# Quantising the first 512 feed-forward tokens by token quarters, and interleaving the first two gate/up units

**Profile.** One profiled execution on the slowest core, in us unless ns is written; L12 is line 12 of the kernel. 1 busy time (PEld: TensorE's weight loads), 2 busy tenths in 40 slices (PEclk: granted clock), 3 DMA queues, 4 the chain that ended last, 5 costly groups with the idle time before them and its releaser, 6 DMA issues.

```text
span 214.0 us, 3705 instructions
## 1 busy us (share of the span) xinstructions
PE 204.4 (95%) x1409; PEld 170.0 (79%) x1409; DVE 160.4 (75%) x335; ACT 113.2 (53%) x187; POOL 98.9 (46%) x111
## 2 busy tenths in 40 slices
PE   6999999999999999999999999999999799998894
PEld 3699888799999999999999999999989444433221
DVE  1635477987679578597696886958677889988995
ACT  3496645651246626173281541906328679865960
POOL 1046605422002609049287393794952044771880
PEclk9999999999999999999999999999999999999999
DMA  6999501920000000000101001000000000000028
GB/s 139 357 396 373 210 0 43 318 75 0 3 0 0 3 0 0 3 2 1 36 3 25 9 2 37 3 17 14 3 0 0 5 0 0 2 3 0 0 98 294
DMA packets 12322, 13.22 MB, mean 62 GB/s; under 512 B 3985, under 2 KB 9361, under 8 KB 12305
## 3 DMA queue, kind: packets, MB, share of 16 engines
q1 hardware_dynamic: 12160, 12.98, 18.4%
q10 hardware_dynamic: 144, 0.01, 0.1%
HBM read 10.17 MB, written 2.10 MB: 57 GB/s over the span
## 4 chain that ended last, share of the span: by engine, by line
PE 75%; DVE 18%; ACT 3%; issue 1%; DMA 1%; DVEq 0%; ACTq 0%
PE ps L1108 53%; PE ps L1416 9%; DVE hi L981 3%; PE ps L1092 3%; PE ps L1269 2%; DVE x1T L971 2%; PE ps L1321 2%; DVE hmax L933 2%; DMA x1T<-in_mix_turned 1%; DVE downT L779 1%; PE ps L1234 1%; PE ps L1143 1%; PE ps L1149 1%; PE ps L1240 1%; PE ps L1173 1%
## 5 line engine op out<-in xcount | busy, mean ns | idle before, releaser
L518 ACT ACTIVATE prob<-prob 128x512 f32<-128x512 f32 x32 | 19.8, 620 | 35.4 <-DVE prob L802 35.4
L1108 PE MATMUL ps<-xh,x1h 128*128 128x256 f32 x128 | 36.8, 288 | 0.0
L1056 POOL TENSOR_TENSOR ptl<-prob,pth 128x512 fp32r<-128x512 f32 x16 | 20.3, 1298 | 35.4 <-ACT pth L434 35.4
L1108 PE MATMUL ps<-xh,x1l 128*128 128x256 f32 x128 | 36.1, 282 | 0.0
L1108 PE MATMUL ps<-xl,x1h 128*128 128x256 f32 x128 | 36.1, 282 | 0.0
L1108 PE MATMUL ps<-vh,ptl 128*128 128x258 f32 x112 | 31.6, 283 | 0.0
L779 DVE TENSOR_REDUCE downT<-ps 128x256 f32<-128x1024 f32 x16 | 19.4, 1215 | 10.4 <-PE ps L1108 10.4
L1108 PEld LDWEIGHTS ps<-xl,x1h 128*128 128x128 f32 x128 | 24.4, 191 | 0.1
L1108 PEld LDWEIGHTS ps<-xh,x1h 128*128 128x128 f32 x128 | 24.4, 190 | 0.1
L1056 POOL TENSOR_TENSOR ptl<-prob,xh 128x512 fp32r<-128x512 f32 x13 | 16.5, 1304 | 17.2 <-ACT xh L434 17.2
L1108 PEld LDWEIGHTS ps<-xh,x1l 128*128 128x128 f32 x128 | 24.4, 191 | 0.0
(11 more groups left out here) (216 smaller groups left out, 567.6 us busy)
## 6 DMA issues: line engine op xcount, KB each, us to landing
xTs<-in_x_turned SPq DMA_DIRECT2D x4, 512.0 KB, 9.5
result<-x1T SPq DMA_DIRECT2D x7, 256.0 KB, 2.1
xn<-in_x SPq DMA_DIRECT2D x4, 256.0 KB, 6.1
xn<-in_x SPq DMA_DIRECT2D x2, 512.0 KB, 8.0
wdn<-in_L_ffn_w_down SPq DMA_DIRECT2D x1, 704.0 KB, 6.5
wgn<-in_L_ffn_w_gate SPq DMA_DIRECT2D x1, 640.0 KB, 4.4
wun<-in_L_ffn_w_up SPq DMA_DIRECT2D x1, 640.0 KB, 5.4
a<-in_L_ffn_aux_weight SPq DMA_DIRECT2D x2, 256.0 KB, 6.4
```

Of the source, the lines that this page charges most:

```text
L518: act.activation(prob[:, 2 * k:2 * k + 2, :], prob[:, 2 * k:2 * k + 2, :], ACT.Exp, scale=ATT_SCALE).then_inc(p_ready, 1)
L1056: pool.tensor_tensor(ptl[:, g % 2, 2 * k:2 * k + 2, :], prob[:, 2 * k:2 * k + 2, :], pth[g % 2][:, 2 * k:2 * k + 2, :].bitcast(F32), ALU.s ...
L1108: last = pe.matmul(dst, a, b, start=(n == 0), stop=(n == len(passes) - 1))
```

**Timings so far.**

| | before |
|---|---|
| time, median of 3 runs | 216.19 us (216.13 to 216.32) |
| profiled execution | 215.8 us, span in the profile 214.0 us |
| mean granted TensorE clock | 0.999 of full speed |
| busy over the span: TensorE matmul, VectorE, ScalarE, GpSimd | 95%, 75%, 53%, 46% |

**Task.**

```python
def _act_fake_quant(x, clip_factor):
    scale = jax.nn.sigmoid(clip_factor) * jnp.max(jnp.abs(x)) / QMAX
    return jnp.clip(_ste_round(x / scale), -QMAX - 1.0, QMAX) * scale
...
x1 = x + tanh(linear(mix(x)))                  # first layer
t = attention(cond, x1)                        # second layer
xq = _act_fake_quant(t, clip_x[0])             # one scale for all of t
gate = jnp.einsum('bsh,ih->bsi', xq, _weight_fake_quant(w_gate))
up = jnp.einsum('bsh,ih->bsi', xq, _weight_fake_quant(w_up))
h = _act_fake_quant(jax.nn.silu(gate) * up, clip_down[0])   # one scale for all of h
return x1 + jnp.einsum('bsi,hi->bsh', h, _weight_fake_quant(w_down))
```

**Modification.** The first 512 tokens are now split by tokens: VectorE rounds and widens both feature pieces of tokens 0 to 255, ScalarE those of tokens 256 to 511. TensorE does the first half of unit 0 in two groups of matmuls of 256 columns, the first waiting for VectorE alone, the second for ScalarE alone. The order of the first two units was (unit 0: half 0, half 1), (unit 1: both gates, both ups); it becomes half 0 of units 0 and 1, then half 1 of both, each with gate before up. Silu and multiplication of unit 1 are done by halves too, in the same order, so two semaphores count further. ScalarE's rounding of piece (2, 0) moves behind the four half silus, and VectorE's rounding of (3, 0) behind the four half multiplications. `silus(u)` and `multiplied(u)` follow the new counts.

```diff
+        def silus(u):
+            return u + 3
+        def quarter(t, k):
+            return t[:, :, k * D:(k + 1) * D]
...
 # ScalarE
-            act.activation(x_piece(xi, 0, 1), x_piece(outT, 0, 1), ACT.Copy, scale=col("ix")).then_inc(xi_act, 1)
+            act.activation(quarter(xi, 1), quarter(outT, 1), ACT.Copy, scale=col("ix")).then_inc(xi_act, 1)
             act.wait_ge(xi_act, 1)
-            copy(x_piece(xq, 0, 1), x_piece(xi, 0, 1), xq_act)
+            copy(quarter(xq, 1), quarter(xi, 1), xq_act)
             act.wait_ge(xi_dve, 2)
             copy(x_piece(xq, 1, 0), x_piece(xi, 1, 0), xq_act)
-            act.activation(x_piece(xi, 2, 0), x_piece(outT, 2, 0), ACT.Copy, scale=col("ix")).then_inc(xi_act, 1)
...
-            for u in range(NU):
-                if u == 0:
-                    for a in range(2):
-                        act.wait_ge(gate_ps, (1, sums(0))[a])
-                        silu(0, slice(a * HALF, (a + 1) * HALF))
-                    continue
+            for m, (a, u) in enumerate((a, u) for a in range(2) for u in range(2)):
+                act.wait_ge(gate_ps, m + 1)
+                silu(u, slice(a * HALF, (a + 1) * HALF))
+            act.activation(x_piece(xi, 2, 0), x_piece(outT, 2, 0), ACT.Copy, scale=col("ix")).then_inc(xi_act, 1)
+            for u in range(2, NU):
                 act.wait_ge(gate_ps, sums(u))
...
 # VectorE
-            x_round(0, 0)
-            x_widen(0, 0, 1)
+            dve.tensor_scalar(quarter(xi, 0), quarter(outT, 0), col("ix"), None, ALU.mult).then_inc(xi_dve, 1)
+            dve.wait_ge(xi_dve, 1)
+            dve.tensor_copy(quarter(xq, 0), quarter(xi, 0)).then_inc(xq_dve, 1)
             x_round(1, 0)
             x_round(1, 1)
...
             x_round(2, 1)
-            x_round(3, 0)
...
-            for a in range(2):
-                dve.wait_ge(sil_ready, a + 1)
-                dve.wait_ge(up_ps, (1, sums(0))[a])
-                multiply(0, slice(a * HALF, (a + 1) * HALF))
+            for m, (a, u) in enumerate((a, u) for a in range(2) for u in range(2)):
+                dve.wait_ge(sil_ready, m + 1)
+                dve.wait_ge(up_ps, m + 1)
+                multiply(u, slice(a * HALF, (a + 1) * HALF))
+            x_round(3, 0)
             x_round(3, 1)
-            unit(1)
             hidden_max(0, 2)
             unit(3)
...
 # TensorE
-            for a in range(2):
+            for k in range(2):
+                pe.wait_ge((xq_dve, xq_act)[k], 1)
+                s = slice(k * D, (k + 1) * D)
                 for g in range(2):
-                    ffn_half(0, g, a)
-            for g in range(2):
-                for a in range(2):
-                    ffn_half(1, g, a)
+                    for c in range(DC):
+                        last = pe.matmul(ps[:, 2 * g, s], (gateT, upT)[g][:, c, 0:P], xq[:, c, s], start=(c == 0),
+                                         stop=(c == DC - 1))
+                    if k == 1:
+                        last.then_inc(up_ps if g else gate_ps, 1)
+            for u, a in ((1, 0), (0, 1), (1, 1)):
+                for g in range(2):
+                    ffn_half(u, g, a)
             def gate(u):
-                pe.wait_ge(sil_ready, u)
+                pe.wait_ge(sil_ready, silus(u - 2))
```

More of the change, by code:

```diff
@@ L356, in multiplied @@
             pool_has_it = u in POOL_UNITS
-            return hid_pool if pool_has_it else hid_dve, units_upto(u, pool_has_it) + (not pool_has_it)
+            return hid_pool if pool_has_it else hid_dve, units_upto(u, pool_has_it) + 2 * (not pool_has_it)
         block = ctx.enter_context(nc.Block())
@@ L937, in unit @@
             def unit(u):
-                dve.wait_ge(sil_ready, u + 2)
+                dve.wait_ge(sil_ready, silus(u))
                 dve.wait_ge(up_ps, sums(u))
                 multiply(u)
-            for a in range(2):
-                dve.wait_ge(sil_ready, a + 1)
-                dve.wait_ge(up_ps, (1, sums(0))[a])
-                multiply(0, slice(a * HALF, (a + 1) * HALF))
+            for m, (a, u) in enumerate((a, u) for a in range(2) for u in range(2)):
[3 more added lines that the diff above has]
+            x_round(3, 0)
             x_round(3, 1)
-            unit(1)
             hidden_max(0, 2)
@@ L1075, in _ @@
             for m, u in enumerate(POOL_UNITS):
-                pool.wait_ge(sil_ready, u + 2)
+                pool.wait_ge(sil_ready, silus(u))
                 pool.wait_ge(upc_ready, m + 1)
@@ L1450, in _ @@
                     ffn_half(u, 1, a)
-            pe.wait_ge(sil_ready, NU + 1)
+            pe.wait_ge(sil_ready, silus(NU - 1))
             pe.wait_ge(upc_ready, len(POOL_UNITS))
```

**After the run.** About level: a run takes 0.4% less time than it did.

The changed kernel took 215.66 us (median of 22 runs, 214.43 to 216.61), the kernel before 216.5 us in the same comparison (215.59 to 218.16): a ratio of 0.996, 95% interval 0.9944 to 0.9976. The ratios are not those of the two medians, and differ from them by 0.1 to 0.2% in some runs. The profiled execution took 215.64 us, its span is 213.8 us.

The account below looks back on a forecast made before the run. TensorE's unbroken 19.53 us run of gate and up matmuls was taken to set the end; 0.43 us earlier less 0.02 for the access pattern gave 216.19 - 0.41 = 215.78 us, range 215.45 to 216.2.

Parts of the forecast that it names:

- The main cause: At TensorE's first gate matmul: starting on VectorE's quarter at about 170.5 instead of 170.95 us shortens the run by 0.43 us.
- The price of the small matmuls: In TensorE's first half of unit 0: four matmuls of 256 columns take about 0.43 us, estimated by halving.
- The 0.02 us that I took off for the quarter's access pattern: At the token quarter: its two-piece access pattern costs 0.02 us of the gain.
- It had no gaps to close: In TensorE's 19.53 us run of gate and up matmuls: no gaps, so the gain is 0.43 us and not more.
- Nothing after it should give this back: After the early start: silus, delayed roundings (about 0.7 us left) and VectorE (0.15 us more work, 0.43 idle) lose nothing.
- The way to a slower time: At unit 3: VectorE over 0.9 us later than reckoned, end 0.5 us later, at 216.7 us; chance of slower 0.14.

**Why the prediction was right.**

I predicted 215.78 us, 0.41 us less than before, by one term: TensorE's unbroken run of gate and up matmuls sets the end, and starting it on the 256 tokens that VectorE has ready shortens it by the four matmuls that then run before ScalarE is done, 0.43 us less 0.02. Here "stretch" is the time from the reciprocal of the input scale, before which nothing that the change touches can begin, to VectorE's multiplication of the last unit. Against its points:

- **The main cause, as forecast: the first matmul no longer waits for ScalarE.** It starts 1.30 us after the reciprocal of the input scale (170.75 - 169.45), where it started 1.72 us after (170.95 - 169.23). These 0.42 us reach the end whole: the stretch is 20.93 us instead of 21.35, and 23.4 us follow in both. With the change complete except that the first matmul waits for both engines, the stretch was 21.36 us again.
- **The price of the small matmuls was right.** I halved the row for 512 columns and put four matmuls of 256 columns at 0.43 us; they take 0.43 (170.75 to 171.18). The 0.02 us that I took off for the quarter's access pattern no run shows: VectorE rounded and widened the quarter in 0.49 and 0.43 us, as it did the feature piece before.
- **"It had no gaps to close" was right.** With only the first two units interleaved and the quantisation as before, the stretch was 21.36 us.
- **What the prediction did not say: the token quarters need the interleaving.** With the quarters alone, in the old order of units, the stretch was 21.24 us, since TensorE then wanted the second 512 tokens before VectorE had widened them and 0.31 us were lost to that wait. I reckoned with the new order and had no term for this, so the sum was right, but the diff's two parts are not two independent gains: 0.11 and -0.01 us alone, 0.42 us together.
- **"Nothing after it should give this back" was right, with less in hand than I thought.** I counted on 0.43 us of idle that VectorE had before it multiplies unit 3, and on 0.15 us of more work. The changed kernel has no idle left there: VectorE begins the maximum ahead of unit 3 (176.51) 7.06 us after the reciprocal, where it did so (176.28) 7.05 us after it before, so this engine kept nothing of the early start. The rounding that now stands behind the half multiplications is what I had left out of VectorE's work there: with the two late roundings put back in their old places VectorE again stood idle for 0.54 us before unit 3. Unit 3 is multiplied 9.34 us after the reciprocal instead of 9.76, just in time. The two pieces whose rounding moved were in time as well: GpSimd had widened the last at 178.18 us, and unit 5, which reads them, begins at 178.52.
- **The way to a slower time did not come about.** I had named VectorE as the danger: over 0.9 us later at unit 3 than I reckoned, by the half multiplications and both late roundings, with little idle behind it. By the point above it was later by about 0.3 us (0.42 of early start lost, of which I had reckoned 0.15). Behind unit 3 it also had more idle than I thought, 0.47 us in front of a later maximum and 0.39 before the last multiplication. Putting the two late roundings back changed the stretch by 0.01 us.
- **The size: the mechanism gave 0.42 us, the first measurement 0.84 us.** The rest was not seen again, and I put it down to scatter of the kernel's start; that this is the whole of it in those 22 runs is not shown, since only the profiled executions can be looked into. In twelve profiles the reciprocal came between 169.23 and 171.41 us, for the unaltered kernel before at 169.23 and 170.46, while the stretch behind it repeated to 0.01 us in each kernel that was profiled more than once. Measured twice more, the changed kernel came out at 1.0008 and 0.9994 of the kernel before; all three ratios, weighted by their intervals, give 0.9980, or 0.4 us, but the first and the second lie further apart than their intervals allow. Whether the true gain is above or below 0.2% these times cannot say; the profiles put it at 0.42 us of 216, that is 0.19%. That the first median, 215.66 us, lies so near to the 215.78 of the forecast is in part luck: the kernel before measured 216.5 us beside it, not the 216.19 that the sum starts from.

**What to carry to other kernels.**

Where a matmul group waits for two engines that each prepare one part of the contraction, split the work by columns of the moving operand instead: the engine that is done first can then release matmuls by itself. Check in the same breath what those early matmuls run into next, and put work there that needs no further input; here the early start was worth 0.11 us without that and 0.42 us with it. When a gain is smaller than the scatter of the times, measure it in the profile between two events that enclose the change, and repeat the unaltered kernel to see what moves by itself.

**What the runs showed of the hardware that I had not expected.**

- **The first 17 to 19 us carry nearly all of the scatter, and in the profiles compared here it is the pace of TensorE that differs there.** From the 60 matmuls of the first layer to the reciprocal of the input scale, each of the twelve profiles took 152.10 to 152.17 us; the start of those matmuls ranged from 17.07 to 19.25 us. For the unaltered kernel it was 17.07 us in one profile and 18.31 in the other. Two early groups of eight matmuls in the chain of waits, the first profile and then the second, account for this:

```profile
8.43 1.20 PE ps L1149 x8
9.63 1.96 PE ps L1092 x8
```

```profile
8.26 1.80 PE ps L1149 x8
10.06 2.76 PE ps L1092 x8
```

  They took 4.56 us instead of 3.16, without idle in front of them, after a start 0.17 us earlier: that is the difference of 1.23 to 1.24 us. One matmul of the first group lasts 275 ns in the one profile and 421 in the other (medians), one of the second 379 and 622, although the profile gives a granted clock of 1.00 for both. In the run with the early start taken away, whose 60 matmuls came last, the same matmuls last 421 and 634 ns, and there the profile shows the lower clock. Its timeline of TensorE, and one of its windows (us, busy time and count of TensorE's matmuls, weight loads, VectorE, ScalarE and GpSimd, then the granted clock, the DMA share and GB/s):

```profile
7.89 1.44 PE L1154 MATMUL ps<-diag,wl 128*128 128x128 f32 x5 [1.33 <-DMA wl<-in_L_cond_weight]
```

```profile
8.00:9.00 1.00, 1.00 (x5) 1.00 (x6) 0.53 (x1) 0.00 (x0) 0.00 (x0) 0.50 1.10 406
```

  TensorE had idled 1.33 us for the weights, and in each window from 8 to 14 us it ran at a granted clock of 0.50, its level of 1.2 GHz, although it was busy all that time. The weights had not come late: the matmuls that need them began at 7.89 us here and at 8.22 in the first profile of the kernel before. TensorE was early, since five matmuls of 512 columns ahead of them took 1.24 us here and 2.29 there. The run with the interleaving alone shows a similar wait (1.62 us) and a clock of 0.50 from 8 to 11 us. So the matmuls of the second profile of the kernel before went at the pace of the lower level, though its clock row reads 1.00. Why TensorE keeps that pace longer in one execution than in another was not tried.
- **Small matmuls cost hardly more per column, each with its own weight load.** In the run where VectorE rounds its quarter in one operation and widens it in two, eight of 128 columns took 0.45 us (170.66 to 171.11), 0.056 each:

```profile
170.66 0.27 PE L1447 MATMUL ps<-xq,gateT 128*128 128x128 bf16 x2 [0.51 <-DVE xq L920]
...
171.11 0.28 PE L1447 MATMUL ps<-xq,gateT 128*128 128x128 bf16 x2
```

  Those of 256 columns took 0.108 each (eight from 170.75 to 171.62 in the changed kernel), of 512 columns 0.216 (two from 170.95 to 171.38 in the kernel before). The Trainium skill, "TensorE: Matmul & The Clock Gate", section "Back-to-back issue gap", gives N / 2.4 + 2.5 ns for a single pair at the full clock, which is 0.056, 0.109 and 0.216 us and agrees. The same section states about 81 ns and 131 ns, at 128 and 512 columns, for streams in which each matmul has its weight load; these streams are of that kind and do not show it; the measurement decides.
